# Fourth layer's attention: Wq Wk^T multiplied once on the chip, a bias moved to GpSimd, and new orders of the two lanes

## The diff under test

In stage 0 TensorE multiplies the two heads' Wq and Wk^T once; ScalarE copies the products next to Wv in a ring slot, and they are stored in DRAM as `pairs`. Every batch then loads `pairs` in place of Wk, Wq and Wv (512 KB a piece, before 768 KB). Q is computed with the product, and the scores read `xnT` and `ctxT` themselves as keys: the K matmuls, their copies and the step `k61` are gone. GpSimd adds b2 to norm2 ahead of the sum, and the bias matmul of `f6` is gone. The buffer `attT` has a place of its own, the next context is loaded at step `b4` instead of `v61`, and both order strings are new. In the new `END` the steps without a partner are the last 2 and no longer the last 14, so `fillers("xt7", 46)` gives 0 and `y70`, `y71` of batch 2 stand behind `xt7` of the last batch.

```diff
+                if b == 0:
+                    yield "n1"
+                    for a in range(2):
+                        pe.wait_ge(heads_loaded[a], 16)
+                        o = room(("WW", a), next(banks))
+                        for i in range(2):
+                            ins = mm(o[:, i * D:(i + 1) * D], lambda k: raw_heads(a, 0)[:, k, i * P:(i + 1) * P],
+                                     lambda k: raw_heads(a, 1)[:, k, :], range(2))
+                        full(ins, ("WW", a))
...
-                yield "k61"
+                yield "v61"
                 wait_piece2(pe, b, LAST1 + 1)
-                for h in range(2):
-                    chan_major((b, "K6", 1, h), next(banks), W2(b, LAST1 + 1, 0, 512, 2), h * P, ctxT)
...
-                    chan_major((b, "K6", 0, h), next(banks), W2(b, LAST1, 0, 512, 2), h * P, xnT[h_])
-                    chan_major((b, "Q6", 0, h), next(banks), W2(b, LAST1, 512, 512, 2), h * P, xnT[h_])
+                    chan_major((b, "Q6", 0, h), next(banks), W2(b, LAST1, 0, 512, 2), h * P, xnT[h_])
...
-                            ins = mm(o[:, 0:n], lambda k: tiles.Q6[:, k, tok(t)], lambda k: tiles.K6[a][:, k, 0:n], range(2), stop=(a == 1))
+                            ins = mm(o[:, 0:n], lambda k: tiles.Q6[:, k, tok(t)], lambda k: (xnT[h_], ctxT)[a][:, k, 0:n], range(2), stop=(a == 1))
...
-                    token_major((b, "f6", i), next(banks), i, tiles.h6, W2(b, LAST1 + 2, 512, 512, 2), "b2")
+                    token_major((b, "f6", i), next(banks), i, tiles.h6, W2(b, LAST1 + 2, 512, 512, 2))
...
+                    if name == "n6b":
+                        yield "h6"
+                        pool.wait_ge(xn_ready[h_], NT * (normed + 5))
+                        g.tensor_tensor(tiles.n2b, tiles.n2, row("b2", NT), ALU.add).then_inc(n2b_ready, 1)
+                        pool.wait_ge(n2b_ready, b + 1)
...
-                for h in range(2):
-                    copy((b, "K6", 1, h), tiles.K6[1][:, h, :])
...
-                    copy((b, "K6", 0, h), tiles.K6[0][:, h, :])
...
+                dve.wait_ge(n2b_ready, b + 1)
                 for i in range(2):
                     o = two(got(dve, (b, "f6", i)))
-                    taken(V.tensor_tensor(n1[:, 2 * i:2 * i + 2, :], o, n2[:, 2 * i:2 * i + 2, :], ALU.add), (b, "f6", i))
+                    taken(V.tensor_tensor(n1[:, 2 * i:2 * i + 2, :], o, tiles.n2b[:, 2 * i:2 * i + 2, :], ALU.add), (b, "f6", i))
```

More of the change, by code:

```diff
@@ L46 @@
 SHARED1, TILE1, LAST1 = (1, 2 + NTILE), 2, 3 + NTILE
-PIECES2 = (1024,) + (1536,) * (2 + NTILE) + (1536, 1536, 1024) + (1536,) * 3
+PIECES2 = (1024,) + (1536,) * (2 + NTILE) + (1024,) * 3 + (1536,) * 3
 COLS = [("bq", 4), ("bk", 4), ("lgam", 2), ("hgam", 2), ("lb1", 1), ("hb1", 8), ("bred", 2),
@@ L138 @@
 SECOND += ["gather", "g9", "u9", "y90", "y91", "joined"]
-SECOND += ["n6", "k61", "v61", "n6a", "xt6", "kq0", "kq1", "v60"] + [f"a{t}" for t in range(NT + 2)] + ["at", "q61"]
+SECOND += ["n6", "v61", "n6a", "xt6", "kq0", "kq1", "v60"] + [f"a{t}" for t in range(NT + 2)] + ["at", "q61"]
 SECOND += [f"b{t}" for t in range(NT + 2)] + ["n6b", "nt", "h6", "f6", "n6c", "n6d", "n7", "n7a", "xt7"]
 SECOND += [f"m{m}" for m in range(6)] + ["y70", "y71"]
[L142 to L149, removed]
+WEAVE = ("sfsfffsffsffsfffsffsfsfsfffsfsffsfffsfsffsfsfsffsfsffsfsfsfsfsssfssfssffsfffffssfssfsfsfsfsfsffsffsf"
+         "sfsffffsffsfffssffsssfffffsfsfsffsfssffsfsfsffsfffssffffsfsfssffsfsffffffsfffsffsfffsfsfsfffsfffffsf"
+         "fsfsfffsffsffssfssffsfsffsffsfssfffsffs")
+END = ("ffffsffsfffsffsssfffffffsfsffsfffsfffsfffffffffffffffffffffsfffffffsfsffssfffssffffsffffsfffffsfffff"
+       "ffsfffsffsffffffffffssfffffffffffffsffssfsffsffffsffffffffsssfsfsffffffsfsffffffffffffsfsffsfsffsffs"
+       "ffsfsfssssfffsfsfssfsffssfsfsfffffsfssfsfsssfsfffsfsffsffsffsffsffsfsfsfffsfsffffsfffsssffffffsffsfs"
+       "fffffffsffssfsfsffffffsffffffsff")
 assert WEAVE.count("f") == len(FIRST) and WEAVE.count("s") == len(SECOND)
@@ L188, in before, with network @@
     return each * b if lane_of(b) else other * NB
-def network(nc, x_in, ctxT_in, ctxs_in, first_in, second_in, experts_in, wint_in, cols_in, rows_in, const_in, constb_in, out):
+def network(nc, x_in, ctxT_in, ctxs_in, first_in, second_in, experts_in, heads_in, wint_in, cols_in, rows_in, const_in, constb_in, out):
     stack = ExitStack()
@@ L219, in W2, with raw_heads @@
             return ring2[:, (len(PIECES2) * b + i) % NSLOT2, at:at + n].rearrange("p (k n) -> p k n", k=k)
+        def raw_heads(a, part):
+            return ring2[:, TILE1 + a, 512 * part:512 * part + 512].rearrange("p (k n) -> p k n", k=2)
         def col(name, i=0):
@@ L324, in network @@
         slots_out = nc.dram_tensor("slots_out", (NTILE * P, D), F32, kind="Internal").ap()
+        pairs = nc.dram_tensor("pairs", (2 * P, 1024), F32, kind="Internal").ap()
         ar = Area(one, ONE)
@@ L401, in __init__ @@
                 ar = Area(t, size)
-                K6, V6 = [None, None], [None, None]
-                K6[0] = v3(ar.take(2 * S), 2)
+                V6 = [None, None]
+                self.attT = v3(ar.take(2 * S), 2)
                 self.att = v3(ar.take(NT * D), NT)
@@ L406, in __init__ @@
                 V6[0] = v3(ar.take(NT * D), NT)
-                K6[1] = v3(ar.take(2 * S), 2)
+                self.n2b = v3(ar.take(NT * D), NT)
                 V6[1] = v3(ar.take(NT * D), NT)
-                self.K6, self.V6 = K6, V6
+                self.V6 = V6
                 self.Q6 = v3(ar.take(2 * S), 2)
@@ L413, in __init__ @@
                 self.n2 = self.att
-                self.attT = K6[0]
                 self.h6 = self.Q6
@@ L430, in network @@
         setup_step = sem("setup_step")
+        heads_loaded = [sem(f"heads_loaded{i}") for i in range(2)]
+        pairs_stored = sem("pairs_stored")
+        n2b_ready = sem("n2b_ready")
         x_loaded = [sem(f"x_loaded{i}") for i in range(2)]
@@ L1061, in second @@
                     down(1, i)
-                yield "k61"
+                yield "v61"
                 wait_piece2(pe, b, LAST1 + 1)
-                for h in range(2):
-                    chan_major((b, "K6", 1, h), next(banks), W2(b, LAST1 + 1, 0, 512, 2), h * P, ctxT)
-                yield "v61"
                 for i in range(2):
-                    token_major((b, "V6", 1, i), next(banks), i, ctxT, W2(b, LAST1 + 1, 1024, 512, 2))
+                    token_major((b, "V6", 1, i), next(banks), i, ctxT, W2(b, LAST1 + 1, 512, 512, 2))
                 yield "xt6"
@@ L1076, in second @@
                         both_taken(b, "xT6")
-                    chan_major((b, "K6", 0, h), next(banks), W2(b, LAST1, 0, 512, 2), h * P, xnT[h_])
-                    chan_major((b, "Q6", 0, h), next(banks), W2(b, LAST1, 512, 512, 2), h * P, xnT[h_])
+                    chan_major((b, "Q6", 0, h), next(banks), W2(b, LAST1, 0, 512, 2), h * P, xnT[h_])
                 yield "v60"
                 for i in range(2):
-                    token_major((b, "V6", 0, i), next(banks), i, xnT[h_], W2(b, LAST1, 1024, 512, 2))
+                    token_major((b, "V6", 0, i), next(banks), i, xnT[h_], W2(b, LAST1, 512, 512, 2))
                 for a in range(2):
@@ L1087, in second @@
                             for h in range(2):
-                                in_sbuf(pe, (b, "K6", a, h))
                                 in_sbuf(pe, (b, "Q6", a, h))
@@ L1124, in second @@
                         for h in range(2):
-                            chan_major((b, "Q6", 1, h), next(banks), W2(b, LAST1 + 1, 512, 512, 2), h * P, tiles.attT)
+                            chan_major((b, "Q6", 1, h), next(banks), W2(b, LAST1 + 1, 0, 512, 2), h * P, tiles.attT)
                 yield "nt"
@@ L1195, in load_second @@
                     sp.dma_start(to, experts_in[bass.ds(expert * P, P), :]).then_inc(loaded, 16)
-                elif i < LAST1 + 3:
-                    i -= NTILE
-                    sp.dma_start(to, second_in[i * P:(i + 1) * P, 0:PIECES2[i + NTILE]]).then_inc(loaded, 16)
+                elif i < LAST1 + 2:
+                    i -= LAST1
+                    sp.dma_start(to, pairs[i * P:(i + 1) * P, :]).then_inc(loaded, 16)
+                elif i == LAST1 + 2:
+                    sp.dma_start(to, second_in[3 * P:4 * P, 0:PIECES2[i]]).then_inc(loaded, 16)
                 else:
@@ L1229, in _ @@
                 load_piece2(0, i)
+            for a in range(2):
+                sp.dma_start(ring2[:, TILE1 + a, :], heads_in[a * P:(a + 1) * P, :]).then_inc(heads_loaded[a], 16)
             sp.wait_ge(cleared, 1)
@@ L1244, in first @@
                 load_piece1(n + 1)
+                if b == 0:
+                    yield "sc"
+                    for a in range(2):
+                        in_sbuf(sp, ("WW", a))
+                        sp.dma_start(pairs[a * P:(a + 1) * P, :], ring2[:, TILE1 + a, 512:1536]).then_inc(pairs_stored, 16)
                 yield "c22"
```

(28 more changed lines are left out.)

## What the kernel has to compute

```python
def attention_head(x_k, x_v, x_q, Wk, Wq, Wv, use_mask):
    K = x_k @ Wk                      # 512x256 @ 256x256
    V = x_v @ Wv
    Q = x_q @ Wq
    score = einsum('bqd,bkd->bqk', Q, K) / sqrt(Lk)      # causal mask if use_mask
    return softmax(score) @ V
att   = attention_head(inputs, inputs, inputs, Wk1, Wq1, Wv1, use_mask=True)
norm  = layer_norm(att + inputs, gamma, beta)
att2  = attention_head(context, context, att, Wk2, Wq2, Wv2, use_mask=False)
norm2 = layer_norm(att2 + norm, gamma, beta)
h     = leaky_relu(norm2 @ W1 + b1)
ff    = h @ W2 + b2
norm3 = layer_norm(ff + norm2, gamma, beta)
return relu(norm3)
```

## The kernel as it stood

| | |
|---|---|
| Time, median of 3 runs | 1738.19 us (1733.1 to 1753.56) |
| Profiled execution | 1740.69 us, span 1738.9 us |
| TensorE matmul busy | 1572.0 us (90%) |
| VectorE / ScalarE / GpSimd busy | 1097.9 / 518.1 / 208.2 us |
| Chain that ended last | PE 58%, DVE 13%, ACT 3% |
| Mean granted TensorE clock | 0.936 of full |

### Profiler output for the unedited kernel

How to read it: one execution, slowest core, us unless ns; L and a number is a source line. 1 busy time by engine, 2 the same in 40 slices (tenths; PEclk the granted TensorE clock), 3 DMA queues, 4 the chain that set the end, 5 groups by cost and what they waited for, 6 DMA issues and landing times.

```text
span 1738.9 us, 25478 instructions
## 1 busy us (share of the span) xinstructions
PE 1572.0 (90%) x8462; PEld 1046.6 (60%) x8462; DVE 1097.9 (63%) x4708; ACT 518.1 (30%) x1140; POOL 208.2 (12%) x335
## 2 busy tenths in 40 slices
PE   7998997889999899789999889878999988899998
PEld 3555654567766556457767556545667755685564
DVE  4665768666557864775665776677666675545543
ACT  2336112234442212223353221323353232223220
POOL 2010001020210101020120110201300020202000
PEclk9999998889999999889999889968999998999999
DMA  8000111055311112034521101200234330662100
GB/s 326 2 25 19 38 52 49 1 180 176 131 68 37 50 38 80 25 111 159 174 79 49 55 28 63 65 1 1 97 110 159 123 100 19 209 216 72 37 31 12
DMA packets 41889, 142.03 MB, mean 82 GB/s; under 512 B 4768, under 2 KB 20128, under 8 KB 39328
## 3 DMA queue, kind: packets, MB, share of 16 engines
q1 hardware_dynamic: 38688, 132.01, 22.4%
q0 software_dynamic: 3072, 8.39, 1.4%
HBM read 124.26 MB, written 16.12 MB: 81 GB/s over the span
## 4 chain that ended last, share of the span: by engine, by line
PE 58%; DVE 13%; ACT 3%; issue 3%; DMA 2%; POOL 2%; SPq 0%; DVEq 0%; POOLq 0%; ACTq 0%
PE ps L552 38%; PE ps L706 2%; PE ps L729 2%; PE ps L640 2%; PE ps L655 2%; DVE small L1753 2%; PE ps L844 1%; PE ps L567 1%; PE ps L689 1%; DVE two L1862 1%; PE ps L916 1%; ACT one L1538 1%; PE ps L1033 1%; POOL slots_in L1443 1%; DMA ring<-in_experts 1%
## 5 line engine op out<-in xcount | busy, mean ns | idle before, releaser
L552 PE MATMUL ps<-xnT,ring 128*128 128x512 f32 x576 | 275.9, 630 | 12.5 <-DVE xnT L1747 5.2
L552 PEld LDWEIGHTS ps<-xnT,ring 128*128 128x128 f32 x576 | 113.5, 203 | 144.6 <-issue 135.0
L1538 ACT ACTIVATE one<-ps,small 128x288 f32<-128x288 f32 (+2 forms) x256 | 104.9, 459 | 232.9 <-DVE small L1921 232.9
L552 PE MATMUL ps<-ring,two 128*128 128x256 f32 x516 | 129.6, 393 | 1.1 <-issue 0.9
L552 PE MATMUL ps<-two,ring 128*128 128x128 f32 (+1 forms) x768 | 117.6, 308 | 7.0 <-DVE two L2253 4.2
L1921 DVE CUSTOM_DVE_ANT_0 ps<-ps,constb 128x288 f32<-128x288 f32 (+2 forms) x256 | 99.5, 430 | 38.5 <-PE ps L640 25.4
L1946 DVE COPY one<-ps 128x512 f32<-128x512 f32 (+1 forms) x144 | 85.8, 596 | 44.1 <-PE ps L655 37.4
L552 PEld LDWEIGHTS ps<-two,ring 128*128 128x128 f32 x768 | 97.4, 199 | 21.8 <-issue 20.7
L1342 POOL TENSOR_SCALAR small<-small 128x4 f32<-128x4 f32 x44 | 13.2, 299 | 809.1 <-DVE small L1756 809.1
L552 PEld LDWEIGHTS ps<-ring,two 128*128 128x128 f32 x516 | 97.7, 198 | 20.5 <-issue 8.3
L844 PEld LDWEIGHTS ps<-small,onesk 128*128 128x128 f32 x384 | 65.0, 191 | 73.9 <-DVE small L2002 49.5
(11 more groups left out here) (340 smaller groups left out, 2906.3 us busy)
## 6 DMA issues: line engine op xcount, KB each, us to landing
ring<-in_experts SPq DMA_DIRECT2D x60, 768.0 KB, 4.4
ring<-in_first SPq DMA_DIRECT2D x16, 1024.0 KB, 4.8
ring<-in_second SPq DMA_DIRECT2D x16, 768.0 KB, 4.5
ring<-in_first SPq DMA_DIRECT2D x12, 768.0 KB, 4.3
ring<-in_wint SPq DMA_DIRECT2D x12, 768.0 KB, 4.2
two<-slots_in SPq DMA_DIRECT2D x9, 640.0 KB, 6.0
slots_out<-two SPq DMA_DIRECT2D x45, 128.0 KB, 4.4
ring<-in_second SPq DMA_DIRECT2D x8, 512.0 KB, 3.6
```

The lines of the kernel that those rows point to most:

```text
L552: ins = T.matmul(out_, lhs(k), rhs(k), start=start and k == ks[0], stop=stop and k == ks[-1])
L1538: taken(A(probs[:, slot_of(u), j, 0:WIN[qt]], psb((b, "S", u, j))[:, 0:WIN[qt]], ACT.Exp, bias=nm[:, u % 2, j:j + 1], scale=-1.0), (b, "S" ...
```

## Measured

The edit saved 0.58% of the run time.

The changed kernel took 1736.54 us (median of 20 runs, 1723.93 to 1741.57) beside 1744.85 us for the kernel before (20 runs, 1733.1 to 1754.38): ratio 0.9942, 95% interval 0.9923 to 0.9961, so 0.6% faster and within 1%. The forecast was 1712 us with a range up to 1730.

The account below looks back on a forecast made before the run. TensorE was taken to bound the kernel, busy 1572.0 of 1738.9 us. The sum 1738 - 32 (work) + 6 (waits) + 4 (tail clock) gave 1716 us, lowered to 1712 us for fitted orders, range 1694 to 1730.

Parts of the forecast that it names:

- The work that goes: TensorE's interleaved stages: 32 K matmuls (28 to 31 us) and 16 bias matmuls (7 us) go, 4 us added; about 32 us less.
- A fifth lost to waits, 6 us: Where VectorE or ScalarE ends the wait, shorter TensorE work only lengthens idle time; 6 us of the saving lost.
- 4 us for a low clock behind the tail's wait, once its fillers are gone: Tail, behind the open wait ahead of xt7: ten records at the low clock, 0.81 us each, would cost 4 us.
- The new orders as a gain of 4 us, from 1716 to 1712: Step orders fitted to the shorter steps: expected a little less than the sum of 1716 us, so 1712 us.
- The sum without it, 22 us less than before: Whole kernel before any gain from new orders: 1738 - 32 + 6 + 4 = 1716 us.
- The rival, a lower clock in the whole run: Whole run: looser stream drops mean clock from 0.936 to 0.91, costing 44 us, about 1750 us; slower by over 1%: 0.05.
- The starting point: Time of the kernel before from which the sum subtracts, taken as 1738 us.

## Afterwards

### Why the prediction was wrong

The main cause of the small gain is the clock in one stretch. The change took about 35 us of useful matmuls and 10 us of tail fillers (matmuls that only filled a wait) from TensorE, and the new order of the last stage let TensorE fall to 1.2 GHz for most of the last batch's first-layer attention: the granted clock there was 0.54 over 103.6 us (0.50 from 1140 to 1220 us), where it had been 0.76. With 75 useless matmuls put among those attention steps and nothing else changed, the clock there rose to 0.84 and the time fell by 8.5 us (4.2 to 12.9), although TensorE had more to do. Beside the kernel before on the same chip (1746.69 us) the change was worth 14.5 us without them and 23 us with them, where I had forecast 26. With the old last order put back alone, the clock there was 0.77 and the time 1724.05 us, a ratio of 0.989 to the kernel before, where the whole change had 0.994.

- **The work that goes: right.** I counted 28 to 31 us for the K matmuls and 7 us for the bias, less 4 us for the new product, about 32 us net. The eight new matmuls take 3.6 us; the step with the bias fell from 5.2 to 3.5 us in the last batch. In the two profiled executions TensorE's busy time without the loss by the low clock fell from 1480.8 to 1435.7 us, 45 us, of which 10 are the tail fillers that only filled a wait.
- **A fifth lost to waits, 6 us: near enough.** Idle time rose from 166.9 to 172.1 us. It includes the tail's wait that the fillers had covered. With the old last order, where these are kept, the two profiled executions show 8 and 10 us more idle time than before, in traces that lack 16 matmul records; a second execution of the changed kernel, whose trace lacks 15, shows 4.2 us more idle time than the first, so about half of the 8 to 10 us may be no wait at all. GpSimd's addition is not among the causes: it takes 2.4 us a batch, and the sum behind it waited for TensorE.
- **4 us for a low clock behind the tail's wait, once its fillers are gone: too much.** The wait is 11.2 us, the transposes behind it took 1.94 us against 1.41, the next 24 records 6.66 us against 5.34. That is 1.9 us, and the 48 records after them ran at full clock (20.76 against 20.84 us).
- **The new orders as a gain of 4 us, from 1716 to 1712: the step that failed.** I gave them this gain without reading them. The sum without it, 22 us less than before, is borne out: with both old orders the change took 18 us off (ratio 0.9897, 0.9864 to 0.9931). With the new orders the ratio was 0.9942, and 0.991 in a second set of runs, so they cost some 2 to 8 us instead, as far as intervals that touch can tell. The new last order says outright that 21 attention steps, `u9` to `u29`, follow each other with nothing of the second lane between them, and the kernel before had a clock of only 0.76 in this attention, with second-lane matmuls among its steps. There 20.5 us of second-lane matmuls had cost no time: with them the steps took 105.3 us, without them 103.6 us, since each of the small attention matmuls took nearly twice as long (scores 1.33 us a step for 0.75). This work then had to be done later: what follows the attention took 522.2 us and not 513.7, even though two batches' K and bias matmuls had gone from it; with the old last order it took 505.3 us.
- **The rival, a lower clock in the whole run: the right mechanism in the wrong place.** I had it as a looser stream that lets the mean fall from 0.936 to 0.91, at 44 us, and only as a way to a slower kernel (5%); a clock that eats up most of the gain had no term in the sum. The profiled mean did fall to 0.911, and the loss by it rose from 91.2 to 131.5 us, by 40. It isn't a looser stream everywhere: the last batch's attention has 20 of the 40 (90.13 us at 0.54 against 87.62 us at 0.76), and the second batch's, under the new middle order, 12 (133 us at 0.81 against 132 us at 0.90; in a second execution the clock was 0.85). Over 20 runs the mean clock of the changed kernel is 0.915, that of the kernel before 0.930 in 11 runs, so the typical loss is smaller than that of these two executions.
- **The starting point.** I subtracted from 1738.19 us, the median of three runs; over 20 runs it is 1744.85 us. The same sum would have ended near 1719, still 18 us below what was measured.

That the vanished K matmuls lower the mean clock by themselves is not borne out: with both old orders the change ran at a mean clock of 0.929, the kernel before beside it at 0.930, and took 1728.73 us, 1.0% less than before.

What stays open is the price of the new orders as a whole. On the kernel before, the new last order changed nothing (ratio 1.0008, 0.9976 to 1.0041), although it lowered the clock of the same stretch to 0.55; what made up for that isn't shown. On the changed kernel the old orders are 0.1 to 0.5% better, by which runs of the whole change one takes (0.991 and 0.994 against 0.990), with intervals that touch. So the low clock of the attention is shown, and that lifting it gives 8.5 us; that the new orders were the worse choice is not. The useless matmuls were not tried under the old order. There the clock was 0.77 in one execution and 0.67 in another, so they might have gained time there too, and not all of the 8.5 us need be the new order's doing. The new middle order, tried beside the old last one, lowered the second batch's clock from 0.90 to 0.85 at no cost that the runs show (1724.05 us with it, 1728.73 us without). The added idle time was not divided among its causes.

The Trainium skill ("TensorE: Matmul & The Clock Gate", section "HAM oscillation — how this bites in real kernels") puts a return of the low clock down to TensorE's waits for data between short bursts of matmuls. The tail of this trace shows such a return behind its wait of 11.2 us, a clock of 0.50 from 1691.5 to 1695 us, at a cost of 1.9 us. The stretch at 0.50 in the attention differs: TensorE was busy there for 72.31 of 80 us, and no wait exceeded 1.4 us. The measurement decides here.

### What to carry to other kernels

Before matmuls are moved out of a stretch, read its granted clock: where it is between the two levels, dense matmuls may be holding it up at no cost, and moving them away may leave the stretch as long as it was and make them cost time where they land. A count of TensorE's work says what can be gained; a table of busy time, loss by the clock and idle time, stage by stage, says where it went. And an order of steps is part of a change like any other line: read the longest run of one lane in it.

### What was not expected of the hardware

TensorE stayed at 1.2 GHz for 80 us while 90% busy (72.31 of 80.0 us), with matmuls of few rows (32x288 scores) or few columns (128x32) among 128x128 transposes. With three bf16 128x512 matmuls a step, 0.22 us each, the granted clock was 0.96 from 1140 to 1220 us and a pair of steps took 5.31 us in place of 7.06: 75 useless matmuls made the kernel 8.5 us faster.
